# Four-layer model on one core: the step-size polynomial of the third layer's scans moved from VectorE to GpSimd

## The chip, the cores and the metric

One core of one Trainium2 chip runs the whole program. The metric is the device time of one launch in microseconds; of several launches the median counts. Three runs of the kernel before took 2134.89 us (median), 2132.89 us and 2136.93 us.

## What is computed

A residual stream x of 4 x 512 tokens of 128 features passes through four layers. Each layer normalizes x, feeds the result to a mixing block and to a mixture of experts, and adds both to x. Layers one, two and four mix by attention. The third one, which the change touches, mixes by a selective state-space scan:

```
x_and_res = xn @ in_proj_w.T + in_proj_b
x_in = silu(x_and_res[..., :128]);  res = x_and_res[..., 128:]
ssm = x_in @ x_proj_w.T + x_proj_b            # 16 step-size features, Bm (128), Cm (128)
delta = clip(softplus(dlt_raw @ dt_proj_w.T + dt_proj_b), 1e-05, 0.1)
A = clip(-exp(A_log), -5, -0.01)              # 16 decays for each feature
per token:  h = clip(h * exp(A * delta) + B * delta * x, -100, 100)
            y = sum over the 16 states of h, * C + D_param * x
out = (y * silu(res)) @ out_proj_w.T + out_proj_b
```

Its experts are 8 in number, two chosen for each token, with a shared hidden layer of 256.

## The kernel before

All of the third layer after its normalization is one block of five engine programs in `scan_and_ffn`. T is 512 tokens and B is 4 batches, so one tile is 128 features by 512 tokens, float32. In each batch the recurrence is run as S = 16 scans, one for each state.

**Step size.** `size_input(b)` (L1650) has VectorE read the projection from PSUM, add a bias and cap it, into `z[:, b % 2]`. `exp_z(b)` (L1560) has ScalarE take the exponential in place. softplus is then log(1 + z), a polynomial of degree seven without a constant term, with the seven numbers in `LOG1P`. `log_terms(b, n)` (L1661) does it in seven VectorE instructions, one for each n from 2 to 8, all on the one tile `lp`: at n = 2 a multiply and add, at n = 3 a product with z, from n = 4 on (lp + c) * z in one instruction. `step_size(b)` (L1673) clamps the result into `delta[:, b % 2]`.

**What hangs on delta.** ScalarE's `decays(b)` (L1564) makes `da_slow` and the 16 decay tiles `da`. GpSimd makes `xd` = delta * xi (L1608). VectorE's `state_input(b, n)` (L1677) at n = 11 to 15 makes the scan input `u` and a bound on the state's size; if the bound is above a limit, `guard(b)` (L1709) runs a slow exact loop, which these inputs don't need.

**The scan loop** on VectorE (L1826) sets the order. For each batch b and slot n from 0 to 15 it waits for decay tile n of b and for room in a ring of four `h` tiles, runs the scan (L1833), then `prepare_slot(b + 1, n)` (L1699) for the next batch, then `weigh(t)` (L1733): two additions of gated expert outputs from PSUM into x (L1743). After slot 3 it runs `mix(b - 1)` (L1754), which multiplies the summed states of the batch before by `cr`; after slot 10 `add_out(b - 1)` (L1761). The polynomial of batches 1 to 3 thus lies in slots 2 to 8 of the batch before, and delta in slot 9. For batch 0 all this is written out between the router's small instructions ahead of the loop (L1788 to L1802).

**TensorE** (L1505) sums the 16 states of a batch in PSUM by products with the identity, each after its scan, and puts in between the expert products (`experts`, every fourth slot), the projections for the next batch and the output products of the batch before. `h` tiles come free when summed (`added`).

**GpSimd** (L1597) has for each batch, in this order: `xd`, after delta(b); `cr` = cm * res (L1612), which for b >= 1 waits for `mixed` to reach b, given by `mix(b - 1)`; `xp` (L1613), the input times a per-partition scalar; `dr` (L1617); and for b = 1, 2 a memset (L1620) after `sum_full`. It runs them in order, once each batch.

The queues of SyncE hold no transfer inside this stage; the weights are loaded ahead of it.

Of the kernel before, what the change touches and what calls it, by code (L numbers as in the profile page):

```python
# [10 lines left out]
ALU = mybir.AluOpType  # L11
# [4 lines left out]
B, T = 4, 512  # L16
# [1311 lines left out]
LOG1P = (1.0, -0.49999995, 0.33332896, -0.24986669, 0.1980376, -0.15143938, 0.0804507)  # L1328
# [16 lines left out]
def scan_and_ffn(nc, k, tag, capacity):  # L1345
# [21 lines left out]
    with ExitStack() as ctx:  # L1367
        ph = Phase(nc, ctx, tag)
# [16 lines left out]
        z = ph.sb("z", [P, 2, T])  # L1385
        lp = ph.sb("lp", [P, T])
# [22 lines left out]
        routed, shares_ready, both_ready, counted, folded, fold_ready, a_raw, a_exp, e_ready, z_ready, poly, delta_ready, xd_ready = (  # L1409
            ph.sem(s) for s in ("routed", "shares_ready", "both_ready", "counted", "folded", "fold_ready", "a_raw", "a_exp",  # L1410
                                "e_ready", "z_ready", "poly", "delta_ready", "xd_ready"))
# [1 line left out]
            "u_ready", "slow_ready", "da_ready", "peak_ready", "checked", "scanned", "added", "sum_full", "corr_zero"))  # L1413
        mixed, cr_ready, dr_ready, o_full, o_read, link, size_ready, top_ready, table = (ph.sem(s) for s in (
            "mixed", "cr_ready", "dr_ready", "o_full", "o_read", "link", "size_ready", "top_ready", "table"))
        xp_ready = ph.sem("xp_ready")
        lg = k.logits[:, 0:NT * E].rearrange("p (m e) -> p m e", e=E)
        block = ctx.enter_context(nc.Block())

# [1 line left out]
        def _(pe):  # L1421
# [45 lines left out]
            def experts(p):  # L1467
                for name in fills_of(p):
                    _, b, i, half = name
                    m_read(("hid", b, 1))  # L1470
                    ps, full = m_open(name)
                    for c in range(2):
                        last = pe.matmul(ps[:, :], hid[:, b, c, i * P:(i + 1) * P],
                                         wd[:, c, 4 * half:4 * half + 4, :].rearrange("p e d -> p (e d)"),
                                         start=(c == 0), stop=(c == 1))
                    last.then_inc(full, 1)
# [119 lines left out]
        @block.gpsimd  # L1596
        def _(pool):  # L1597
            pool.memset(corr[:, 0, :], 0.0).then_inc(corr_zero, 1)
            pool.memset(corr[:, 1, :], 0.0).then_inc(corr_zero, 1)
            pool.wait_ge(k.s2_in, 16 * N_LOADS)  # L1600
            for b in range(B):
                for name in (("res", b), ("xi", b)):
                    i = place[name]
                    pool.wait_ge(m_free[i % NB], i // NB + 1)
                if b:
                    pool.wait_ge(u_ready, b)
                pool.wait_ge(delta_ready, b + 1)
                pool.tensor_tensor(xd[:, :], delta[:, b % 2, :], xi[:, b, :], ALU.mult).then_inc(xd_ready, 1)  # L1608
                pool.wait_ge(x_free, turn[("cm", b)] + 1)
                if b:  # L1610
                    pool.wait_ge(mixed, b)
                pool.tensor_tensor(cr[:, :], cm[:, :], res[:, b, :], ALU.mult).then_inc(cr_ready, 1)  # L1612
                pool.tensor_scalar(xp[:, :], xi[:, b, :], dpar[:, 0:1], None, ALU.mult).then_inc(xp_ready, 1)  # L1613
                pool.wait_ge(xp_ready, b + 1)
                if b >= 2:
                    pool.wait_ge(o_full, b - 1)
                pool.tensor_tensor(dr[:, b % 2, :], xp[:, :], res[:, b, :], ALU.mult).then_inc(dr_ready, 1)  # L1617
                if 1 <= b < B - 1:
                    pool.wait_ge(sum_full, b)
                    pool.memset(corr[:, (b + 1) % 2, :], 0.0).then_inc(corr_zero, 1)  # L1620

        @block.vector
        def _(v):
# [26 lines left out]
            def size_input(b):  # L1650
                v.wait_ge(fold_ready, 2)
                i = turn[("dt", b)]
                v.wait_ge(x_full, i + 1)
                if b >= 2:
                    v.wait_ge(delta_ready, b - 1)
                v.tensor_scalar(z[:, b % 2, :], x_ps[:, :], b_fold[:, 0:1], float(np.log(0.2)), ALU.add, ALU.min)\
                    .then_inc(x_free, 1)
                v.wait_ge(x_free, i + 1)
                v.sem_inc(z_ready, 1)

            def log_terms(b, n):  # L1661
                zb = z[:, b % 2, :]
                if n == 2:
                    v.wait_ge(e_ready, b + 1)
                    chain(v.tensor_scalar(lp[:, :], zb, LOG1P[6], LOG1P[5], ALU.mult, ALU.add))
                elif n == 3:
                    settle()
                    chain(v.tensor_tensor(lp[:, :], lp[:, :], zb, ALU.mult))
                else:
                    settle()  # L1670
                    chain(v.scalar_tensor_tensor(lp[:, :], lp[:, :], LOG1P[8 - n], zb, ALU.add, ALU.mult))

            def step_size(b):  # L1673
                settle()
                v.tensor_scalar(delta[:, b % 2, :], lp[:, :], 1e-5, 0.1, ALU.max, ALU.min).then_inc(delta_ready, 1)

            def state_input(b, n):  # L1677
                ub = u[:, b % 2, :]
                if n == 11:
                    v.wait_ge(xd_ready, b + 1)  # L1680
                    v.wait_ge(x_free, turn[("bm", b)] + 1)
                    v.tensor_tensor(ub, bm[:, :], xd[:, :], ALU.mult).then_inc(u_ready, 1)
                if n == 12:
                    v.wait_ge(u_ready, b + 1)
                    v.scalar_tensor_tensor(s1[:, :], ub, -1.0, ub, ALU.mult, ALU.max).then_inc(size_ready, 1)
                if n == 13:
                    v.wait_ge(size_ready, b + 1)
                    v.wait_ge(da_ready, b * (S + 1) + 1)
                    v.tensor_tensor_scan(s2[:, :], da_slow[:, :], s1[:, :], 0.0, ALU.mult, ALU.add).then_inc(slow_ready, 1)
                    v.wait_ge(slow_ready, b + 1)  # L1690
                    v.tensor_reduce(peak[:, :], s2[:, :], AX.X, ALU.max).then_inc(peak_ready, 1)
                if n == 15:
                    i = turn[("peak", b)]
                    v.wait_ge(x_full, i + 1)
                    v.tensor_reduce(top[:, :], x_ps[0:1, 0:P], AX.X, ALU.max).then_inc(x_free, 1)
                    v.wait_ge(x_free, i + 1)
                    v.tensor_scalar(flag[:, b:b + 1], top[:, :], NEAR, None, ALU.is_lt).then_inc(checked, 1)

            def prepare_slot(b, n):  # L1699
                if n == 1 and b >= 2:  # L1700
                    size_input(b)
                if 2 <= n <= 8:
                    log_terms(b, n)
                if n == 9:
                    step_size(b)
                if n >= 11:
                    state_input(b, n)
# [25 lines left out]
            def weigh(j):  # L1733
                p, e = j // 4, j % 4
                for name in fills_of(p):
                    _, b, i, half = name
                    q = place[name]
                    tile = b * QT + i
                    if e == 0:
                        v.wait_ge(m_full[q % NB], q // NB + 1)  # L1740
                    if tile in latest:
                        v.wait_ge(*latest[tile])
                    ins = v.scalar_tensor_tensor(k.x[:, tile, :], m_ps[q % NB][:, e * P:(e + 1) * P],  # L1743
                                                 gate[:, tile, 4 * half + e:4 * half + e + 1], k.x[:, tile, :],
                                                 ALU.mult, ALU.add)
                    if e == 3:
                        ins.then_inc(m_free[q % NB], 1)
                        latest[tile] = (m_free[q % NB], q // NB + 1)
                    else:
                        ins.then_inc(link, 1)  # L1750
                        links[0] += 1
                        latest[tile] = (link, links[0])
# [892 lines left out]
def program(nc, d, out):  # L2645
    with ExitStack() as ctx:
# [102 lines left out]
        with ExitStack() as c2:  # L2749
            ph = Phase(nc, c2, "l2")  # L2750
            k.s2_in, k.wd_in = ph.sem("s2_in"), ph.sem("wd_in")
            loads, late = scan_tiles(nc, c2, k, d)

            def early(sp):
                for dst, src in loads:
                    sp.dma_start(dst[:], src).then_inc(k.s2_in, 16)
                sp.dma_start(late[0][:], late[1]).then_inc(k.wd_in, 16)

            norm_and_logits(nc, k, "n2", d["f2_wr"], 8, early=early)
            scan_and_ffn(nc, k, "s2", N * 5 // 32)  # L2760
# [72 lines left out]
```

## Time and profile before

| | us |
|---|---|
| median of three runs | 2134.89 |
| the profiled execution | 2137.22 |
| its span, first to last instruction | 2135.4 |
| TensorE busy | 1912.6 (90%) |
| VectorE busy | 1525.5 (71%) |
| ScalarE busy | 979.4 (46%) |
| GpSimd busy | 563.6 (26%) |

Busy shares are means over the whole program, whose layers have different limits. The scans of the third layer run from 851 to 994 us of the span; what bounds them must be read in that stretch. Times in rows are us from the start of the span; in groups by line the mean of one instruction is in ns. Engines are called PE (TensorE), DVE (VectorE), ACT (ScalarE) and POOL (GpSimd).

### The profile page before, as it was taken

Reading aid. Unit: us, or ns where it says so; the run is one execution under the profiler, and the core shown is the slowest. Engines: PE = TensorE matmul, PEld = TensorE weight load, DVE = VectorE, ACT = ScalarE, POOL = GpSimd, SP = SyncE. Lnnn points to the kernel's source line nnn. Section 1 sums busy time; section 2 is a strip of 40 time slices with the busy share of each in tenths; the row PEclk is TensorE's granted clock in tenths of the full one; section 3 lists DMA queues with packets and bytes.
Section 4 is the critical chain, followed back from the end, with each engine's and each line's share of the span. In section 5 each row is a group of like instructions: output and inputs, shape, how many; then the busy total and the mean of one; then the engine's idle time right before and its main releaser. Section 6 shows DMA issues by size and latency. Waiting matters only on the chain. (4 is left out here: it accounts for less than half of the span.)

```text
span 2135.4 us, 31607 instructions
## 1 busy us (share of the span) xinstructions
PE 1912.6 (90%) x9672; PEld 1007.3 (47%) x9672; DVE 1525.5 (71%) x4802; ACT 979.4 (46%) x2286; POOL 563.6 (26%) x967
## 2 busy tenths in 40 slices
PE   5599997459999967898899999999999999999998
PEld 3233332336655534344344444444444444466666
DVE  6577776537677656998788878878887777755554
ACT  4176764224376645240333333333333333277676
POOL 2466650430044421111000000000000000177777
PEclk9689998679999987999999999999999999999999
DMA  8532220852022100001244444431122211434442
GB/s 286 133 54 28 36 59 5 323 115 60 22 44 41 42 7 29 1 0 47 60 109 109 108 117 103 99 99 60 60 67 65 76 60 40 138 120 124 125 129 79
DMA packets 140765, 175.13 MB, mean 82 GB/s; under 512 B 15236, under 2 KB 117801, under 8 KB 139960
## 3 DMA queue, kind: packets, MB, share of 16 engines
q1 hardware_dynamic: 130328, 149.37, 24.4%
q0 software_dynamic: 10272, 23.73, 5.1%
q8 instruction: 82, 1.34, 0.3%
q14 instruction: 83, 0.68, 0.1%
HBM read 118.58 MB, written 54.48 MB: 81 GB/s over the span
## 5 line engine op out<-in xcount | busy, mean ns | idle before, releaser
L2501 DVE SCALAR_TENSOR_TENSOR x<-f_m,f_gs,x 128x128 f32<-128x128 f32 x1024 | 348.4, 343 | 86.2 <-PE f_m L2334 81.3
L598 DVE TENSOR_REDUCE a_nmax<-a_s 128x1 f32<-128x512 f32 (+3 forms) x512 | 278.7, 584 | 119.6 <-PE a_s L414 61.9
L2501 DVE SCALAR_TENSOR_TENSOR f_val<-f_m,gate,f_val 128x128 f32<-128x128 f32 x896 | 304.6, 342 | 68.2 <-PE f_m L2334 63.2
L2087 POOL TENSOR_SCALAR a_lg<-a_lg,a_rinv 128x256 f32<-128x256 f32 (+1 forms) x256 | 210.7, 843 | 486.5 <-DVE a_rinv L2124 486.1
L2334 PE MATMUL f_m<-f_wv,xnT 128*128 128x512 f32 x512 | 262.6, 597 | 4.7 <-DVE f_val L2501 4.7
L2334 PE MATMUL f_m<-f_wo,f_oT 128*128 128x512 f32 x512 | 261.5, 595 | 2.2 <-DVE f_val L2501 1.1
L519 ACT ACTIVATE a_pT<-a_st 128x512 f32<-128x512 f32 (+3 forms) x512 | 228.6, 520 | 30.3 <-PE a_st L440 14.0
L414 PE MATMUL a_s<-t_kp,t_qp 96*128 96x512 bf16 (+3 forms) x512 | 166.9, 361 | 4.5 <-DVEq L582 4.3
L437 PE MATMUL a_st<-t_qp,t_kp 99*128 99x512 bf16 (+3 forms) x512 | 163.0, 353 | 1.2 <-ACT a_pT L519 1.2
L2334 PEld LDWEIGHTS f_m<-f_wo,f_oT 128*128 128x128 f32 x512 | 95.5, 190 | 127.1 <-issue 107.4
L2050 ACT ACTIVATE a_lg<-a_lg,a_nmax 128x256 f32<-128x256 f32 (+1 forms) x256 | 120.9, 476 | 30.8 <-DVE a_nmax L2117 30.8
L2342 PE MATMUL f_s<-xnT,f_qT 128*128 128x512 f32 x256 | 134.4, 607 | 0.0
L2423 ACT ACTIVATE f_val<-f_m,gate 128x128 f32<-128x128 f32 x128 | 46.9, 367 | 183.2 <-PE f_m L2334 179.6
L2334 PEld LDWEIGHTS f_m<-f_wv,xnT 128*128 128x128 f32 x512 | 90.5, 192 | 85.5 <-issue 70.0
L2117 DVE CUSTOM_DVE_ANT_0 a_lg<-a_m,a_rel 128x256 f32<-128x256 f32 (+1 forms) x256 | 85.0, 386 | 62.5 <-issue 62.5
L2444 ACT COPY f_pT<-f_t 128x512 f32<-128x512 f32 x128 | 74.9, 585 | 119.4 <-PE f_t L2350 119.1
L452 PE MATMUL a_o<-a_pT,t_vp 128*32 128x512 f32 (+3 forms) x1024 | 115.4, 525 | 15.9 <-ACT a_pT L519 10.4
L526 ACT CAST t_qp<-a_m 3x512 bf16<-3x512 f32 x128 | 73.9, 577 | 118.6 <-PE a_m L425 118.0
L2294 POOL DMA_DIRECT2D band<-f_hole x16 | 18.6, 1160 | 390.4 <-PE f_m L2334 390.4
L2360 PE MATMUL f_o<-f_pT,f_val 128*128 128x512 f32 x256 | 115.2, 592 | 0.0
L2350 PEld LDWEIGHTS f_t<-ident,f_prob 128*128 128x128 f32 x512 | 63.8, 141 | 70.2 <-issue 65.9
L2579 DVE TENSOR_REDUCE f_nmax<-f_s 128x1 f32<-128x512 f32 x128 | 87.2, 681 | 6.2 <-PE f_s L2342 6.2
(397 smaller groups left out, 3435.2 us busy)
## 6 DMA issues: line engine op xcount, KB each, us to landing
a_rel<-band SPq DMA_DIRECT2D x64, 512.0 KB, 4.5
band<-f_hole POOLq DMA_DIRECT2D x16, 1032.0 KB, 9.7
f_wv<-f_wv_in SPq DMA_DIRECT2D x32, 512.0 KB
f_wo<-f_wo_in SPq DMA_DIRECT2D x32, 512.0 KB, 3.5
band<-f_rows SPq DMA_DIRECT2D x64, 256.0 KB, 3.9
w_gate_up<-f_wgu_in SPq DMA_DIRECT2D x4, 1536.0 KB, 18.6
t_qp<-parts SPq DMA_DIRECT2D x192, 32.0 KB
t_kp<-parts SPq DMA_DIRECT2D x192, 32.0 KB
```

The costliest lines, as they stand in the source:

```text
L414: last = pe.matmul(ps[:, 0:n], qp[0:MR, h, qt * P:(qt + 1) * P], kp[0:MR, h, 0:n], start=True, stop=not causal)
L437: last = pe.matmul(out[:, q0:T], kp[0:KT, i % H, kt * P:(kt + 1) * P], qp[0:KT, i % H, q0:T], start=True, stop=not causal)
L452: last = pe.matmul(o_ps[32 * j:32 * j + 32, q0:T], vp[:, g % 4, kt, j, :], pT[:, g % 2, j, kt, q0:T], start=(kt == 0), stop=(kt == QT - 1) ...
L519: act.activation(pT[:, g % 2, i % 4, kt, q0:T], st_ps[w % R][:, q0:T], ACT.Exp).then_inc(exp_done, 1)
L598: v.tensor_reduce(nmax[:, h % 4, qt:qt + 1], s_ps[(b * H * QT + u) % R][:, 0:n], AX.X, ALU.max, negate=True)\
L2050: last = act.activation(lg[:, g % 2, half, p, c0:c0 + w], lg[:, g % 2, half, p, c0:c0 + w], ACT.Exp, bias=nmax[:, g % 2, p, qt:qt + 1], sc ...
L2087: last = pool.tensor_scalar(lg[:, g % 2, half, p, c0:c0 + n], lg[:, g % 2, half, p, c0:c0 + n], rinv[:, g % 2, p, qt:qt + 1], None, ALU.mult)
L2334: pe.matmul(ps[:, :], left, w[:, g % 2, i % 2, :], start=True, stop=True).then_inc(full, 1)
L2342: pe.matmul(s_ps[u % 2][:, :], qT[:, g % 2, qt * P:(qt + 1) * P], tokens(g), start=True, stop=True).then_inc(s_done, 1)
L2360: last = pe.matmul(o_ps[:, :], val[:, g % 3, kt, :], pT[:, g % 2, kt, :], start=(kt == 0), stop=(kt == QT - 1))
L2501: ins = v.scalar_tensor_tensor(out, ps[:, e * P:(e + 1) * P], gate, out, ALU.mult, ALU.add)
L2579: v.tensor_reduce(nmax[:, u % 4:u % 4 + 1], s_ps[u % 2][:, :], AX.X, ALU.max, negate=True)\
```

## The change

For batches 1 to 3 the polynomial is computed by GpSimd. `prepare_slot` returns at once for n = 2 to 8, and at n = 9 VectorE waits for `poly_done` before it clamps. GpSimd's program gets `polynomial(b + 1)` at the end of each iteration b < 3: one multiply-add, five pairs of product and addition, and a last product, each waiting for the one before it through `pool_step`. It waits for `e_ready` (the exponential of that batch) and `delta_ready` (the clamp of the batch before, which read `lp`). Batch 0 keeps the path on VectorE.

```diff
-        xp_ready = ph.sem("xp_ready")
+        xp_ready, poly_done, pool_step = (ph.sem(s) for s in ("xp_ready", "poly_done", "pool_step"))
@@ in the program of GpSimd
             pool.memset(corr[:, 1, :], 0.0).then_inc(corr_zero, 1)
+            terms = [0]
+
+            def term(ins):
+                terms[0] += 1
+                ins.then_inc(pool_step, 1)
+                pool.wait_ge(pool_step, terms[0])
+
+            def polynomial(b):
+                zb = z[:, b % 2, :]
+                pool.wait_ge(e_ready, b + 1)
+                pool.wait_ge(delta_ready, b)
+                term(pool.tensor_scalar(lp[:, :], zb, LOG1P[6], LOG1P[5], ALU.mult, ALU.add))
+                for c in LOG1P[4::-1]:
+                    term(pool.tensor_tensor(lp[:, :], lp[:, :], zb, ALU.mult))
+                    term(pool.tensor_scalar(lp[:, :], lp[:, :], c, None, ALU.add))
+                pool.tensor_tensor(lp[:, :], lp[:, :], zb, ALU.mult).then_inc(poly_done, 1)
+
@@ at the end of its loop over the batches
                 if 1 <= b < B - 1:
                     pool.wait_ge(sum_full, b)
                     pool.memset(corr[:, (b + 1) % 2, :], 0.0).then_inc(corr_zero, 1)
+                if b + 1 < B:
+                    polynomial(b + 1)
@@ in the program of VectorE
             def prepare_slot(b, n):
+                if 2 <= n <= 8:
+                    return
+                if n == 9:
+                    v.wait_ge(poly_done, b)
                 if n == 1 and b >= 2:
                     size_input(b)
```

## Rows read from the trace of the kernel before

**Rows 1.** Busy time by stretch: start:end, length, engine busy (instructions), PEclk, DMA.

```profile
888.00:925.00 37.00, 32.88 (x87) 14.30 (x86) 36.78 (x62) 12.53 (x20) 7.03 (x5) 1.00 0.00 0
```

**Rows 2.** Waits of VectorE, 851 to 994 us: us in total, times, longest.

```profile
DVE s_h L1833 <- PE s_sum L1525: 2.0, 3, 0.8
DVE s_h L1833 <- ACT s_da L1572: 0.9, 1, 0.9
```

**Rows 3.** Groups by line, VectorE, 851 to 1000 us: count, busy, mean ns, idle.

```profile
L1743 DVE SCALAR_TENSOR_TENSOR x<-s_m,s_gate,x 128x128 f32<-128x128 f32 x128 | 37.8, 335 | 0.3
L1671 DVE SCALAR_TENSOR_TENSOR s_lp<-s_lp,s_z 128x512 f32<-128x512 f32 x15 | 13.0, 870 | 0.0
...
L1668 DVE TENSOR_TENSOR s_lp<-s_lp,s_z 128x512 f32<-128x512 f32 x3 | 2.0, 663 | 0.0
...
L1665 DVE TENSOR_SCALAR s_lp<-s_z 128x512 f32<-128x512 f32 x3 | 1.2, 398 | 0.0
```

**Rows 4.** VectorE in order of time, batch 3 (slots 6 to 8): start, us.

```profile
976.39 1.21 DVE L1833 TENSOR_TENSOR_SCAN s_h<-s_da,s_u 128x512 f32<-128x512 f32 x1
...
978.03 1.74 DVE L1833 TENSOR_TENSOR_SCAN s_h<-s_da,s_u 128x512 f32<-128x512 f32 x1
...
980.19 1.21 DVE L1833 TENSOR_TENSOR_SCAN s_h<-s_da,s_u 128x512 f32<-128x512 f32 x1
```

**Rows 5.** GpSimd in order of time, before the loop and in batch 1.

```profile
839.67 1.57 POOL L1613 TENSOR_SCALAR s_xp<-s_xi,s_dpar 128x512 f32<-128x512 f32 x1
841.33 1.27 POOL L1617 TENSOR_TENSOR s_dr<-s_xp,s_res 128x512 f32<-128x512 f32 x1
...
895.67 2.05 POOL L1612 TENSOR_TENSOR s_cr<-s_cm,s_res 128x512 f32<-128x512 f32 x1 [22.79 <-DVE s_y L1759]
897.70 2.00 POOL L1613 TENSOR_SCALAR s_xp<-s_xi,s_dpar 128x512 f32<-128x512 f32 x1
899.78 1.26 POOL L1617 TENSOR_TENSOR s_dr<-s_xp,s_res 128x512 f32<-128x512 f32 x1
900.98 0.52 POOL L1620 MEMSET s_corr<- 128x512 f32 x1
```

**Rows 6.** ScalarE in order of time, batch 1.

```profile
890.06 0.63 ACT L1562 ACTIVATE s_z<-s_z 128x512 f32<-128x512 f32 x1 [8.07 <-DVEq L1659]
```

**Rows 7.** VectorE in order of time: first scans, mix, delta.

```profile
851.27 1.22 DVE L1833 TENSOR_TENSOR_SCAN s_h<-s_da,s_u 128x512 f32<-128x512 f32 x1 [0.90 <-ACT s_da L1572]
...
886.48 1.23 DVE L1833 TENSOR_TENSOR_SCAN s_h<-s_da,s_u 128x512 f32<-128x512 f32 x1 [0.44 <-PE s_sum L1525]
...
894.85 0.68 DVE L1759 TENSOR_TENSOR s_y<-s_sum,s_cr 128x512 f32<-128x512 f32 x1
...
909.87 0.39 DVE L1675 TENSOR_SCALAR s_delta<-s_lp 128x512 f32<-128x512 f32 x1
...
926.24 1.22 DVE L1833 TENSOR_TENSOR_SCAN s_h<-s_da,s_u 128x512 f32<-128x512 f32 x1 [0.78 <-PE s_sum L1525]
...
949.09 0.40 DVE L1675 TENSOR_SCALAR s_delta<-s_lp 128x512 f32<-128x512 f32 x1
```

**Rows 8.** GpSimd in order of time, batch 3.

```profile
972.84 2.05 POOL L1612 TENSOR_TENSOR s_cr<-s_cm,s_res 128x512 f32<-128x512 f32 x1 [21.91 <-DVE s_y L1759]
974.87 2.47 POOL L1613 TENSOR_SCALAR s_xp<-s_xi,s_dpar 128x512 f32<-128x512 f32 x1
977.42 1.27 POOL L1617 TENSOR_TENSOR s_dr<-s_xp,s_res 128x512 f32<-128x512 f32 x1
```

**Rows 9.** VectorE in order of time, ahead of the loop.

```profile
849.58 0.17 DVE L1823 TENSOR_SCALAR s_tot<-s_tot 128x16 f32<-128x16 f32 x1
```

**Rows 10.** Granted clock of a stretch (columns as rows 1), and TensorE in order of time.

```profile
945.00:950.00 5.00, 5.00 (x19) 4.25 (x19) 5.00 (x12) 0.48 (x1) 0.34 (x1) 0.50 0.00 0
...
948.62 1.91 PE L1525 MATMUL s_sum<-s_h,ident 128*128 128x512 f32 x2
...
972.61 3.60 PE L1473 MATMUL s_m<-s_wd,s_hid 128*128 128x512 f32 x8
```

## The prediction, made before the changed kernel was run

> **What bounds the kernel now.** The table of stretches comes first, because the change touches only the scan stage, about 851 to 999 us of the 2135.4 us span. In a stretch the size of one batch VectorE is busy 36.78 of 37 us, TensorE 32.88, ScalarE 12.53 and GpSimd 7.03 [rows 1]. The waits of VectorE over the whole scan loop say the same from the other side: 2.9 us of idle time in 143, in four pieces [rows 2]. So VectorE's queue is the length of this stage, and what leaves that queue shortens it one for one, as long as nothing that VectorE waits for becomes late. That second half is where this change is decided, and for it I read GpSimd's queue in order of time.
>
> The groups by line give the pieces beside the scans [rows 3]: 128 expert additions of 0.34 us, and per later batch one first term (0.40 us), one product (0.66 us) and five steps of the form (p + c) * z. The mean of these five is 870 ns only because some were held up; the undisturbed form is as long as the product, 0.66 us. In batch 3, which prepares no further batch, scans start at 976.39 and 978.03 [rows 4]: a bare slot is 1.64 us, though a scan (1.21) and two additions (0.67) add to 1.88. Neighbours thus overlap by 0.08 us at each of three boundaries: scans hold the engine 1.13 us and leave 0.51 between them, and a removed instruction frees 0.58 us (product, steps) or 0.32 us (first term).
>
> **Term 1, removed from VectorE.** Per batch 1 to 3: 0.32 + 6 x 0.58 = 3.8 us, in slots 2 to 8 of the batch before. Three times that is 11.4 us if nothing is late.
>
> **Term 2, when GpSimd can begin.** GpSimd works in order, and `polynomial(b + 1)` stands last in iteration b. For b = 0 it stands behind dr, which ends at 841.33 + 1.27 = 842.6 [rows 5], with both awaited signals long given. For b = 1 and 2 it stands behind cr, which waits for `mixed`, that is for `mix(b - 1)` in slot 3 of the very batch whose slot 9 needs the result. The exp of z is no obstacle: it starts at 890.06, slot 1 [rows 6]. So "a batch ahead" is true of batch 1's polynomial alone.
>
> Count from the first scan of batch 1, 886.48 [rows 7]. Mix stands at 894.85, +8.37, and cr at 895.67, +9.19 [rows 5, 7]. Slot 2 loses 0.32 and slot 3 loses 0.58 ahead of mix, so cr moves to +8.29. From cr to the end of dr I take batch 3, whose slots are as bare as the new ones: 972.84 to 977.42 + 1.27, so 5.85 us [rows 8]; that gives +14.1. The memset adds 900.98 + 0.52 - (899.78 + 1.26) = 0.46 us [rows 5]: the polynomial begins at +14.6.
>
> **Term 3, what the polynomial costs on GpSimd.** It is twelve instructions of 128x512, each with a wait for the one before: one multiply-add, then five pairs of product and addition, and a last product. That is six with one tensor input and six with two, because GpSimd gets no fused form here. The one-input price: xp alone, 1.57 us, and 1.66 from its start to the start of dr, which waits for it [rows 5]. The two-input price: 1.27 us, with the same gap 1.35. So 6 x 1.66 + 6 x 1.35 = 18.1 us. No row shows an immediate one-input form. The nearest below is the memset, 0.52 us, which reads nothing; the nearest above is xp beside scans, 2.47 us [rows 8]. I take 1.57, as the row with the same shape and one input, and keep both ends.
>
> The Trainium skill (GPSIMD Engine Reference, Engine selection) says that elementwise work with one input runs at roughly line rate on GpSimd, and with two inputs about twice as slow as VectorE. The row of xp disagrees on the first half, 1.57 us against 1.27 for two inputs; by the rule the result would lie near that of the second rival below.
>
> **Term 4, the two engines in each other's way.** cr of batch 3 starts beside a scan and takes 2.05 us where it takes 1.27 free, and the scan that is due while dr runs takes 1.74 instead of 1.21 [rows 4, 8]. So a two-input GpSimd instruction and a scan exclude each other. A one-input instruction waits for the scan it meets (xp 2.47), but the scan of 976.39 runs its plain 1.21 us beside it [rows 4]. I price: each product on GpSimd that falls among scans delays VectorE by its 1.2 us less the 0.5 us of additions, so 0.65; each GpSimd instruction that meets a scan waits for its end.
>
> The Trainium skill (SBUF, the section on the two physically separate sides) calls the shared port pair an exclusive lock held for the whole instruction by either side. For two-input instructions the trace agrees, by the 1.74 and 2.05 us above; for xp it does not, by the 1.21. Held to the letter the rule would put about 1 us more on each of four one-input steps in batch 0, and the time 4 us higher.
>
> **Batch 0.** Starting at 842.6 and paced by scans from 851.3 on, each product and addition pair takes about 3.9 us; the polynomial ends near 865.5, before slot 9 (near 869). Two products fall ahead of the loop. The first lies beside VectorE's wait for ScalarE, and the second may hold the tiny instruction at 849.58 [rows 9] for 0.45 us. Four fall among scans, 2.6 us. Net: -3.8 + 3.05 = -0.75 us.
>
> **Batches 1 and 2.** Batch 3's slot 8 begins 7.35 us after its cr (980.19) [rows 4], so here at +15.6, and slot 9's scan, held once for 0.65, runs from +17.9 to +19.0. The first step of the polynomial waits 0.4 us for the scan before slot 8, the second one-input step 1.1 us for slot 9's. Then VectorE stands, from about +19, since `poly_done` is not there, and GpSimd runs undisturbed. End: 14.6 + 18.1 + 1.5 = +34.2. The clamp to delta was at 909.87, +23.39, in batch 1, and at 949.09 - 926.24 = +22.85 in batch 2 [rows 7]. It becomes 10.8 and 11.35 us later. Queued behind VectorE's wait are the additions of slot 9, the six scans of slots 10 to 15, the sums on TensorE that need them, xd, and the decays on ScalarE; nothing else can proceed. After the clamp the batch is what it was. So the saving of term 1 is not lost from the sum but contained in it: VectorE gets to the wait about 4 us sooner and stands there for 15.
>
> **TensorE.** Its work was hidden and gets a hole of some 13 us. At low clock the pair of sum matmuls takes 1.91 us [rows 10], which cost VectorE nothing this time. I take 0.25 us a batch.
>
> **Sum.** -0.75 + 10.8 + 11.35 + 0.5 = +21.9 us. The profiled execution is 2137.2 us (span 2135.4), so 2159.1 in its terms; the median of the three runs, 2134.9, is 2.3 lower, so I predict 2156.8.
>
> **Rivals.**
> First, cheap one-input steps, at the memset's 0.52 + 0.08 us. Only the five steps after slot 9's scan are exposed in each late batch: 5 x 1.06 = 5.3 us less, twice, so +11.3 and 2146. For it: the xp row has a per-partition scalar, these have immediates. Against it: nothing else differs. Chance 0.15.
>
> Second, the low clock after the hole turns into a wait. If the granted clock is 0.5 until the batch ends, the eight matmul pairs left in it cost 0.85 us more each and the experts' group, 3.60 us at full clock [rows 10], 3.4 more: 10 us against a slack of about 6, so 4 us a batch, +8 on top, 2165. Against it: the low stretch round 945 us was short. Chance 0.11.
>
> Third, on the other side: the stall does not exist, and the time falls by at least 11.4 - 3.05 = 8.4 us to 2126.5. The place is slot 9 of batches 1 and 2, due at about +18.5; it decides when twelve steps fit in the 3.9 us from +14.6, 0.33 us each with their waits. The cheapest GpSimd row of this shape is 0.52. Chance 0.02. A polynomial of about 0.9 us a step, which would balance gain and stall, is within 0.2%; chance 0.02.
>
> That the change does not do what it says is excluded by the code: slots 2 to 8 return at once for every later batch, and batch 0 has its own path.
>
> **How the numbers follow.** The forecast holds 0.70: its own spread comes from the one-input price (0.1 us either way is 2 us) and the pacing beside scans. The range 2146 to 2165 reaches to both the cheap steps and the slow clock, and leaves out about 0.15. 0.2% of the time is 4.3 us, about what a measurement of this kernel can tell from no change. Faster 0.02, same 0.02, slower 0.96.
>
> **What would show it.** Right: two idle pieces of VectorE in front of delta, about 15 us each, released by GpSimd; twelve GpSimd instructions starting about 14.6 us into batches 1 and 2; delta at about +34; batch 0 about 1 us shorter; batch 3 unchanged; scans among products at 1.8 to 1.9 us. Wrong: one-input steps far from 1.57 us, a polynomial that starts before cr, or a batch tail longer than 16.4 us.

## The result, and the profile after

The changed kernel takes 2157.89 us (median of five runs, 2155.21 to 2159.22) against 2134.89 us before: a ratio of 1.010, 95% interval 1.0088 to 1.0112, so 18.8 to 23.9 us slower (the medians differ by 23.0). The forecast was 2156.8. The profiled execution took 2158.35 us, its span is 2156.4 us, 21.0 us longer than before.

Not all of the 21 us belong to the change, so I read the scan stage by itself. ScalarE's first table load of the stage stands at 821.52 us before and at 822.99 after; the next layer's first statistics (L98) stand at 1000.53 and 1020.77. Before, and then in the changed kernel:

```profile
821.52 1.28 ACT L1548 ACT_TABLE_LOAD   x1 [3.54 <-PE s_m L1441]
...
1000.53 3.19 DVE L98 BATCH_NORM_STATS2 n_stats<-x 128x6 f32<-128x128 f32 x16 [1.30 <-PEq L48]
```

```profile
822.99 1.28 ACT L1548 ACT_TABLE_LOAD   x1 [3.54 <-PE s_m L1441]
...
1020.77 3.19 DVE L98 BATCH_NORM_STATS2 n_stats<-x 128x6 f32<-128x128 f32 x16 [1.29 <-PEq L48]
```

The stage thus grew from 179.01 to 197.78 us, by 18.8. Over the kernels of this study, whose code ahead of that point is the same, the point lies anywhere from 816.5 to 823.0 us. Single spans cannot be compared to better than that; stages can, to about 0.7 us: that is how much the distance from this table load to the next one, over which the kernels do the same, varies among the traces (5.36 to 6.03 us).

The waits of VectorE, 840 to 1022 us, in the changed kernel (us in total, times, longest):

```profile
DVE s_delta L1694 <- POOL s_lp L1615: 28.7, 2, 14.4
...
DVE s_h L1856 <- PE s_sum L1525: 1.7, 3, 0.8
```

The first line has no counterpart in [rows 2]: twice VectorE stood in front of the clamp until GpSimd's last product. The second is the old small wait, a little smaller. In order of time on VectorE, batches 0 to 2:

```profile
853.73 1.23 DVE L1856 TENSOR_TENSOR_SCAN s_h<-s_da,s_u 128x512 f32<-128x512 f32 x1 [0.91 <-ACT s_da L1572]
...
886.54 1.23 DVE L1856 TENSOR_TENSOR_SCAN s_h<-s_da,s_u 128x512 f32<-128x512 f32 x1 [0.44 <-PE s_sum L1525]
...
903.78 1.72 DVE L1856 TENSOR_TENSOR_SCAN s_h<-s_da,s_u 128x512 f32<-128x512 f32 x1
919.86 0.43 DVE L1694 TENSOR_SCALAR s_delta<-s_lp 128x512 f32<-128x512 f32 x1 [14.36 <-POOL s_lp L1615]
...
936.26 1.22 DVE L1856 TENSOR_TENSOR_SCAN s_h<-s_da,s_u 128x512 f32<-128x512 f32 x1 [0.78 <-PE s_sum L1525]
...
969.59 0.43 DVE L1694 TENSOR_SCALAR s_delta<-s_lp 128x512 f32<-128x512 f32 x1 [14.36 <-POOL s_lp L1615]
...
985.66 1.22 DVE L1856 TENSOR_TENSOR_SCAN s_h<-s_da,s_u 128x512 f32<-128x512 f32 x1 [0.44 <-PE s_sum L1525]
```

Subtract the first scans of the batches, here and in [rows 7] (batch 3 of before starts at 965.48, after a wait for TensorE of 0.79 us). Batch 0 went from 35.21 to 32.81 us, batch 1 from 39.76 to 49.72, batch 2 from 39.24 to 49.40, and the part from the table load to the first scan from 29.75 to 30.74. Batch 3 with the tail is unchanged, 35.05 and 35.11.

GpSimd in order of time, batch 1 of the changed kernel, from cr to the last product; it answers to [rows 5]:

```profile
894.80 2.05 POOL L1629 TENSOR_TENSOR s_cr<-s_cm,s_res 128x512 f32<-128x512 f32 x1 [21.86 <-DVE s_y L1782]
...
901.20 0.94 POOL L1611 TENSOR_SCALAR s_lp<-s_z 128x512 f32<-128x512 f32 x1
902.22 2.20 POOL L1613 TENSOR_TENSOR s_lp<-s_lp,s_z 128x512 f32<-128x512 f32 x1
904.51 2.29 POOL L1614 TENSOR_SCALAR s_lp<-s_lp 128x512 f32<-128x512 f32 x1
906.88 1.26 POOL L1613 TENSOR_TENSOR s_lp<-s_lp,s_z 128x512 f32<-128x512 f32 x1
908.23 1.49 POOL L1614 TENSOR_SCALAR s_lp<-s_lp 128x512 f32<-128x512 f32 x1
...
918.57 1.26 POOL L1615 TENSOR_TENSOR s_lp<-s_lp,s_z 128x512 f32<-128x512 f32 x1
```

GpSimd was idle for 21.9 us ahead of cr, waiting for mix. From there (894.80) to the point where VectorE wants delta (919.86 less its wait of 14.36, so 905.50) are 10.7 us, and cr, xp, dr and the memset took the first 6.4 of them; the polynomial, 18.6 us long, had 4.3 left to hide in. Once VectorE stands, the pairs take an even 2.92 us: 1.26 and 1.49 with a gap of 0.08 each.

### The profile page after: what moved, and what is told of

Same layout as the page of the kernel before. It is cut to its first block and busy times, and to the rows that moved or that the text cites. A ratio compares the mean times of both kernels' runs of the same rounds, so it can differ in the third digit from the quotient of the medians.

```text
span 2156.4 us, 31628 instructions
## 1 busy us (share of the span) xinstructions
PE 1914.0 (89%) x9672; PEld 1010.1 (47%) x9672; DVE 1518.2 (70%) x4781; ACT 978.9 (45%) x2286; POOL 618.3 (29%) x1003
## 5 line engine op out<-in xcount | busy, mean ns | idle before, releaser
L1525 PE MATMUL s_sum<-s_h,ident 128*128 128x512 f32 x128 | 66.5, 636 | 30.4 <-DVE s_h L1856 30.4
```

## The experiments

Six kernels. Two change what the polynomial costs or where it stands, two take the stall away and leave the contention, one leaves only contention, and one uses another engine. Times are medians, ratios are against the kernel before on the same chip; the stage is measured as above.

| | time, us | ratio, 95% interval | stage, us | against before |
|---|---|---|---|---|
| before | 2134.89 | | 179.01 | |
| the change | 2157.89 | 1.0088 to 1.0112 | 197.78 | +18.8 |
| two-operation additions | 2143.96 | 1.0028 to 1.0057 | 189.80 | +10.8 |
| ahead of cr | 2140.69 | 1.0015 to 1.0038 | 186.10 | +7.1 |
| a whole batch ahead | 2136.00 | 0.9984 to 1.0006 | 178.11 | -0.9 |
| both of these | 2133.09 | 0.9966 to 0.9997 | 176.82 | -2.2 |
| polynomial on both engines | 2151.92 | 1.0054 to 1.0104 | 194.39 | +15.4 |
| logarithm on ScalarE | 2123.05 | 0.9924 to 0.9948 | 165.00 | -14.0 |

Beside the experiments the kernel before took 2136.15 us (19 runs; for the two-operation additions, ahead of cr, a whole batch ahead and the logarithm) and 2135.85 us (14 runs; for the other two). In each row the difference of the stages agrees with the interval of the ratio; for the change it lies at the very lower end. Each stage is read from one trace.

### The price of a one-input step

```diff
-                    term(pool.tensor_scalar(lp[:, :], lp[:, :], c, None, ALU.add))
+                    term(pool.tensor_scalar(lp[:, :], lp[:, :], c, 1.0, ALU.add, ALU.mult))
```

> Change: each addition of a coefficient on GpSimd is written with two operations, (lp + c) * 1.0, instead of one; the values are the same. In the changed kernel the multiply-add takes 0.94 us and the one-operation additions 1.49 us. Theory (a one-operation form is the slow one): the five additions fall to about 0.94 us, the stall in front of delta falls from 14.4 to about 12 us in each of batches 1 and 2, and the time by about 5 us, to 2153. Rival (it is the output written over its own input, or the adder, that costs): additions stay at 1.49 us and the time stays at 2158.

GpSimd in order of time, batch 1 of this kernel:

```profile
898.74 1.41 POOL L1614 TENSOR_SCALAR s_lp<-s_lp 128x512 f32<-128x512 f32 x1
900.23 1.26 POOL L1613 TENSOR_TENSOR s_lp<-s_lp,s_z 128x512 f32<-128x512 f32 x1
901.58 0.62 POOL L1614 TENSOR_SCALAR s_lp<-s_lp 128x512 f32<-128x512 f32 x1
902.28 1.27 POOL L1613 TENSOR_TENSOR s_lp<-s_lp,s_z 128x512 f32<-128x512 f32 x1
903.64 0.62 POOL L1614 TENSOR_SCALAR s_lp<-s_lp 128x512 f32<-128x512 f32 x1
```

An addition with a multiplication by one takes 0.62 us, the addition alone 1.49. The theory's direction was right and its size was not: I had read 0.94 off the multiply-add, which still carried a wait for a scan. The output over its own input is not the cause, since it is so in both. Batch 1 is 45.38 us instead of 49.72: 4.34 shorter, and 5 x 0.87 is 4.35. The end of the batch follows GpSimd's polynomial one for one, which is what a stall means. The wait in front of delta fell from 14.4 to 10.0 us, further than the 12 expected.

### Where the polynomial stands in GpSimd's queue

```diff
                 pool.tensor_tensor(xd[:, :], delta[:, b % 2, :], xi[:, b, :], ALU.mult).then_inc(xd_ready, 1)
+                if b + 1 < B:
+                    polynomial(b + 1)
...
-                if b + 1 < B:
-                    polynomial(b + 1)
```

> Change: the polynomial of batch b + 1 is moved in GpSimd's queue from the end of iteration b to right behind xd, ahead of cr, which waits for mix. Nothing is computed differently. Theory (the stall comes from the place behind cr): the polynomials of batches 2 and 3 start when z is ready, about +4.3 us into the batch instead of +14.7, and end near +24; delta comes about 9 us earlier than in the changed kernel, but xd now stands behind cr, xp, dr and the memset, and VectorE waits 1 to 2 us for it at slot 11. Time about 2143. Rival (the stall is the polynomial's length among scans, not where it starts): delta stays near +33 and the time near 2158.

The waits of VectorE in it, 840 to 1000 us:

```profile
DVE s_delta L1694 <- POOL s_lp L1615: 13.9, 2, 6.9
DVE s_u L1701 <- POOL s_xd L1625: 2.2, 2, 1.1
```

The polynomial of batch 2 starts at 887.42, +4.3 into its batch, as soon as the exponential is there. The stall falls from 14.4 to 6.9 us a batch, delta comes 7.9 us earlier in batch 1 (+25.4 for +33.3; 9 were expected), and a new wait of 1.1 us for xd appears behind the postponed cr, xp and dr, as expected. Batches 1 and 2 take 43.16 and 42.82 us. The place behind mix was thus half of the stall. That the other half is z, which is made only in slot 1, is tried next.

### A whole batch ahead

The projection to z, its cap and its exponential move too. Beside the edit above:

```diff
-        aside += [("dt", b)] * (b > 1) + [("bm", b), ("cm", b), ("peak", b)]
+        aside += [("dt", b + 1)] * (b + 1 < B) + [("bm", b), ("cm", b), ("peak", b)]
...
-                        if n == 0 and b:
-                            project_aside(("dt", b + 1))
+                        if n == 0 and b + 2 < B:
+                            project_aside(("dt", b + 2))
...
-                if n == 1 and b >= 2:
-                    size_input(b)
+                if n == 1 and b + 1 < B:
+                    size_input(b + 1)
...
-                if b > 1:
-                    exp_z(b)
+                if b + 1 < B:
+                    exp_z(b + 1)
```

> Change: as the one before, and the projection to z, its cap and its exponential are also done a batch earlier, so that the polynomial can start a whole batch ahead, right after xd. Theory (no stall; what is left is the removed 3.8 us a batch against six two-input GpSimd instructions that hold a scan for 0.5 us each): -0.8 us a batch, -2.4 in all against the kernel before, about 2132.5, no wait of delta on GpSimd. Rival (every GpSimd instruction that reads holds the scans, one-input ones too, about 1 us each): +1.0 x 5 more a batch, about 2147. Second rival (TensorE or another engine takes over): the time stays above 2137 with waits of scans on TensorE.

No wait for GpSimd is left; the time is that of the kernel before (0.9984 to 1.0006), the stage 0.9 us shorter, where 2.4 was expected. The groups by line, VectorE, 845 to 1000 us, show where the removed 11.4 us went. Two of them before, and then this kernel:

```profile
L1833 DVE TENSOR_TENSOR_SCAN s_h<-s_da,s_u 128x512 f32<-128x512 f32 x64 | 81.7, 1277 | 2.9 <-PE s_sum L1525 2.0 <-ACT s_da L1572 0.9
...
L1689 DVE TENSOR_TENSOR_SCAN s_s<-s_da_slow,s_s 128x512 f32<-128x512 f32 x4 | 4.8, 1200 | 1.6 <-ACT s_da_slow L1568 1.6
```

```profile
L1856 DVE TENSOR_TENSOR_SCAN s_h<-s_da,s_u 128x512 f32<-128x512 f32 x64 | 89.8, 1403 | 2.6 <-PE s_sum L1525 1.2 <-ACT s_da L1572 0.9 <-issue 0.4
...
L1708 DVE TENSOR_TENSOR_SCAN s_s<-s_da_slow,s_s 128x512 f32<-128x512 f32 x3 | 5.6, 1877 | 0.0
L1704 DVE SCALAR_TENSOR_TENSOR s_s<-s_u 128x512 f32<-128x512 f32 x3 | 4.1, 1351 | 0.0
L1701 DVE TENSOR_TENSOR s_u<-s_bm,s_xd 128x512 f32<-128x512 f32 x3 | 3.4, 1126 | 0.0
```

Before, the other two (L1704 and L1701) took 0.66 us each. All four are longer here, by 8.1 us in the scans and 5.5 in the nine others, and the waits listed are not longer (2.6 us against 2.9): time in which GpSimd holds VectorE is booked as busy time of the engine that was held.

### Contention alone

From the kernel a whole batch ahead: VectorE computes its own polynomial again and no longer waits for GpSimd's in front of delta, and GpSimd's goes to a tile `lq` that nobody reads. One wait is added, not shown below: `size_input(3)` waits for GpSimd's polynomial of batch 1, which in the trace was over at 854.96, 42 us ahead.

```diff
-                if 2 <= n <= 8:
-                    return
-                if n == 9:
-                    v.wait_ge(poly_done, b)
...
+        lq = ph.sb("lq", [P, T])
...
-                term(pool.tensor_scalar(lp[:, :], zb, LOG1P[6], LOG1P[5], ALU.mult, ALU.add))
+                term(pool.tensor_scalar(lq[:, :], zb, LOG1P[6], LOG1P[5], ALU.mult, ALU.add))
...
```

> Change against the kernel with the polynomial a whole batch ahead: GpSimd's twelve instructions a batch write a tile that nobody reads, and VectorE computes its own polynomial in slots 2 to 8 as in the kernel before. So nothing is taken off VectorE, nothing waits for GpSimd's polynomial, and what is left is the two engines in each other's way. Theory (six two-input instructions a batch hold VectorE, together 10.8 to 12 us over three batches, which is just what the removal gives back): scan stage 10 to 13 us longer than in the kernel before, time about 2147. Rival (the holds are small, and the whole-batch kernel gained nothing for another reason): stage at most 4 us longer, time under 2140.

The stage is 15.4 us longer than before, the time 1.0054 to 1.0104 of it. That is above the 10 to 13 expected, and not all of it is instructions held. From the groups by line of VectorE, 845 to 1000 us:

```profile
L1711 DVE TENSOR_TENSOR_SCAN s_s<-s_da_slow,s_s 128x512 f32<-128x512 f32 x4 | 7.5, 1864 | 0.7 <-ACT s_da_slow L1569 0.7
...
L1687 DVE TENSOR_SCALAR s_lp<-s_z 128x512 f32<-128x512 f32 x3 | 2.7, 887 | 0.0
```

Against before, the 64 scans are 5.2 us longer (86.9 for 81.7), the scans of the bound 2.7, the other two instructions of `state_input` 3.4, and VectorE's own polynomial 1.4 (its one-input first term 1.5, its product 1.0, and the fifteen steps 1.1 less than before): 12.7 us in all. Another 2 us are waits, 4.9 us in front of scans and z instead of 2.9; whether those follow from the holds is not shown, since the projection to z was moved too. The rival, at most 4 us, falls. Thirty-six GpSimd instructions whose results nobody uses cost more than VectorE's polynomial, at 11.4 us, is worth.

### A whole batch ahead, with two-operation additions

The edits of the first and the third experiment together.

> Change: the polynomial a whole batch ahead, with the additions in the two-operation form that took 0.62 us. Theory (the holds come from the six two-input instructions, whose number stays): the batches are within 1 us of those of the whole-batch kernel, time within 2 us of it, though GpSimd's polynomial is 4.4 us shorter a batch. Rival (one-input instructions cost VectorE too, by their length): the stage falls by up to 13 us, 15 instructions by 0.87 us, time about 2123.

The stage is 1.3 us shorter than with one-operation additions, though the busy time of the additions fell from 30.4 to 16.5 us. In detail batches 0 to 2 became shorter by 1.95, 0.98 and 0.84 us, the first by more than the 1 us expected, and the part ahead of the first scan 2.5 us longer, because all six products of batch 1's polynomial, and cr, now fell on the prologue. So the one-input additions hold VectorE little, 1.3 us for 13.9 us of them, and what is left points to the products. Against the kernel before the ratio is 0.9966 to 0.9997: this form of the idea is at best a few us better.

### The logarithm on ScalarE

From the kernel before; in `prepare_slot` the same return and the same wait as in the change.

```diff
+            def log_z(b):
+                act.wait_ge(e_ready, b + 1)
+                act.wait_ge(delta_ready, b)
+                act.activation(lp[:, :], z[:, b % 2, :], ACT.Ln, bias=1.0).then_inc(poly_done, 1)
...
                 if b > 1:
                     exp_z(b)
+                log_z(b)
                 inputs(b)
```

> Change against the kernel before: for batches 1 to 3 ScalarE takes the logarithm of z + 1 right behind the exponential and writes lp; VectorE's seven instructions a batch go, and GpSimd's queue is as before. The logarithm replaces the polynomial. Theory (VectorE's queue is the stage's length, and ScalarE has 8 us of idle time there): -3.8 us a batch, no contention, about 2123.5. Rival (TensorE, busy 32.9 of 37 us, takes over when VectorE gets shorter): waits of scans on TensorE appear, and the time falls by less, to 2127 to 2131. Second rival (table loads of ScalarE delay the decays): a wait of scans on ScalarE, time 2126 or more.

ScalarE in order of time, batch 1 of this kernel:

```profile
886.42 0.63 ACT L1562 ACTIVATE s_z<-s_z 128x512 f32<-128x512 f32 x1 [8.07 <-DVEq L1665]
887.06 1.28 ACT L1567 ACT_TABLE_LOAD   x1
888.36 0.63 ACT L1567 ACTIVATE s_lp<-s_z 128x512 f32<-128x512 f32 x1
...
898.11 1.28 ACT L1573 ACT_TABLE_LOAD   x1
901.63 0.72 ACT L1573 ACTIVATE s_da_slow<-s_delta,s_a_slow 128x512 f32<-128x512 f32 x1 [2.25 <-DVE s_delta L1681]
```

One instruction of 0.63 us and two table loads of 1.28 us replace seven of VectorE, and all of it lies in ScalarE's idle time: 2.25 us of waiting for delta are still left. The time is 2123.05 us, 0.9924 to 0.9948 of before, against 2123.5 expected. The batches take 31.27, 34.75 and 34.41 us. The stage fell by 14.0 us, 2.6 more than the seven instructions are worth by their own length. Most of that can be named: before, cr and dr held two of VectorE's polynomial steps in batch 1 (1.70 and 1.75 us for 0.66), and where a slot is bare they hold a scan instead, for 0.5 us, while the two additions from PSUM run at their usual 0.58 us a pair. That is 1.1 us in batch 1 and 0.5 in batch 2, and the wait at the start of batch 3 is 0.35 shorter.

Busy time of one batch, 883 to 917 us (columns as in [rows 1]):

```profile
883.00:917.00 34.00, 33.90 (x92) 15.43 (x91) 33.59 (x58) 15.72 (x23) 7.50 (x5) 1.00 0.00 0
```

TensorE is now as full as VectorE. The rival that it takes over did not come true: the waits of scans for TensorE are 1.7 us in all, 2.0 before. That a further shortening of VectorE's queue would meet it is likely by this row, and not tried.

## Why the prediction was right, step by step

**Bound.** VectorE's queue is the length of the stage: shown from both sides, by +18.8 us when it stood, and by -14.0 when seven instructions a batch left it for an engine that does not disturb it.

**Start of the polynomial.** cr came at +8.26 (8.29 predicted), the polynomial at +14.66 (14.6). This was the step that made the loss, and it follows from the order of one engine's queue and the wait for mix. Two kernels confirm it: moved ahead of cr the stall halves, and with z made earlier too it is gone.

**Length of the polynomial.** 19.6 us predicted with the waits, 18.6 measured (901.20 to 919.83). The price of the products was right, 1.26. Among the one-input steps, the additions took 1.49 undisturbed instead of 1.57, and the multiply-add 0.62 (in the kernels where it meets no scan; here 0.94 with its wait) instead of 1.57. xp was the right neighbour for the additions, because it too has a single operation. It was the wrong one for the multiply-add, whose price was 0.95 us too high. The waits for scans went the other way: two were forecast, 1.5 us together, and three came, 0.3 us of the multiply-add, 0.9 of the first product (2.20 for 1.26) and 0.8 of the first addition (2.29 for 1.49). A wrong price and a missed wait thus cancelled in part, which was luck.

**Contention.** Each product among scans was priced at 0.65 us; held scans of batches 0 to 2 show 0.51 to 0.53 (1.72 to 1.74 for 1.21). In batch 0 three were held instead of four, since three products, not two, fell ahead of the first scan (853.73). Ahead of the loop the cost was 1.0 us instead of the 0.45 put down. The first product did cost nothing, as forecast: an instruction of the prologue (L1704) took 1.73 us for 0.69, and that lay beside the wait for ScalarE's `da_slow`, which fell from 1.59 us to nothing. The second held L1838, 0.58 us for 0.28, and the third L1848, 1.02 for 0.29. The first scan came 1.0 us later, and batch 0 was 2.4 us shorter. Net -1.4, where -0.75 was forecast.

**Batches 1 and 2.** +10.0 and +10.2 us, where 10.8 + 0.25 and 11.35 + 0.25 were forecast. Delta came at +33.3 in both, where +34.2 was forecast: the multiply-add and the additions, less the longer waits. The rest is the clock term and, in batch 2, a wait at the next batch's start that fell from 0.79 to 0.44 us.

**TensorE's clock.** It fell to the lower of its two levels in the hole, while TensorE was idle, as the windows of the changed kernel show (columns as in [rows 1]):

```profile
910.00:915.00 5.00, 1.77 (x5) 0.46 (x3) 0.00 (x0) 0.00 (x0) 4.74 (x4) 0.91 0.00 0
915.00:920.00 5.00, 0.00 (x0) 0.00 (x0) 0.14 (x1) 0.00 (x0) 4.58 (x4) 0.50 0.00 0
920.00:925.00 5.00, 2.08 (x2) 0.50 (x2) 5.00 (x9) 4.67 (x8) 1.27 (x1) 0.50 0.00 0
925.00:930.00 5.00, 4.91 (x9) 2.19 (x10) 5.00 (x10) 5.00 (x9) 0.00 (x0) 0.72 0.00 0
930.00:935.00 5.00, 4.25 (x11) 1.58 (x10) 4.93 (x11) 0.84 (x2) 0.00 (x0) 1.00 0.00 0
```

It was back at full from 930, before the batch ended at 936.26, with TensorE idle again for a part of the time (4.25 us busy of 5), and the wait at the next batch's start was the old 0.78 us, then 0.44. The 0.25 us a batch should have been nothing, and the rival built on it did not happen.

**The sum.** -1.4 + 10.0 + 10.2 + 0.06 for batch 3 = 18.8 us in the stage, 21.9 forecast. The timed difference, 18.8 to 23.9 us, holds both, so the median's closeness to the forecast is partly luck: by the stage the sum was 3.1 us too high: 1.75 in the polynomial's length, 0.65 in batch 0, 0.5 in the clock and 0.3 in the shorter wait at batch 3's start, less the 0.06 of batch 3.

**The rivals.** "Cheap one-input steps" failed for this kernel, yet its mechanism exists: with two operations written the step costs 0.62 us alone (0.70 with its gap), near the memset's 0.52 from which the rival was priced. The stage is then 10.8 us longer than before, where the rival had said 11.3. The rule of the Trainium skill (GPSIMD Engine Reference, Engine selection), that one-input work runs at roughly line rate, agrees with that form, 0.62 us against 1.26 for two inputs, and not with the one-operation form at 1.49. The prediction put the result by this rule near its second rival; by its own sums it belongs to the first, 2146, since the second is the slow clock at 2165. The rule of the exclusive lock (the Trainium skill, SBUF, the section on the two physically separate sides) was weighed at 4 us more. The trace stays against it for one-input instructions: in the changed kernel the scan at 853.73 takes 1.23 us though a 1.49 us addition began at 852.76.

## What to carry to other kernels

Work moved to an idle engine starts where that engine's queue lets it, so find the instruction it stands behind and what that one waits for, before counting the idle time; here GpSimd's 22 idle us ended with the wait for mix, and 4.3 us were left for the moved work. Between VectorE and GpSimd even a perfectly placed move can be worth nothing: about 0.5 to 1 us was lost for a two-input GpSimd instruction that met a VectorE instruction with all its inputs in SBUF (a scan 1.72 or 2.08 for 1.21, a polynomial step 1.70 for 0.66, even a one-input term 1.42 for 0.40), booked as busy time and not as a wait. ScalarE took the same work for two table loads and one instruction, and gave a kernel that beats both (2123 us).

## What was not expected of the hardware

- A one-input GpSimd instruction of 128x512 float32 with one operation takes 1.49 us (1.57 with a per-partition scalar), and with a second operation that multiplies by one, 0.62 us. More arithmetic was 2.4 times faster. Why is open: the runs show that the second operation does it, and not the place of the output.
- With 36 GpSimd instructions added whose results nobody reads, 18 of them with two inputs, the stage was 15.4 us longer, 12.7 us of it in instructions of VectorE that were held (the projection to z was moved too); shortening the additions by 14 us in all, in the kernel with the polynomial a whole batch ahead, gave back 1.3 us.
